# Rounded head selections over stacked high and low fields, a reordered load list and chunk-major arrays in a two-layer CIN kernel

### Which function is being tuned?

```python
# x: (1024, 32, 64) f32; W0: (128, 1024); W1: (128, 2048)
x0 = inputs                     # (b, 32, d)
z0 = einsum('bhd,bmd->bhmd', x0, x0).reshape(b, 1024, d)
out0 = relu(einsum('bcd,oc->bod', z0, W0) + b0)
h = out0[:, :64]                # (b, 64, d)
z1 = einsum('bhd,bmd->bhmd', h, x0).reshape(b, 2048, d)
out1 = relu(einsum('bcd,oc->bod', z1, W1) + b1)
result = sum(concat([out0[:, 64:], out1], axis=1), axis=-1)   # (1024, 192)
```

### What does the change do?

The seven selections of chunk 0 are made from rounded operands: x0 and the selection matrices are loaded twice, on partitions 0 to 31 and 32 to 63; ScalarE rounds both copies of x0 to float32r, VectorE replaces the lower copy by what the rounding left out, and converts the matrices, so that one float32r matmul over 64 rows adds high and low parts. One more warm-up matmul runs first. hpicks is loaded by GpSimd straight into its place. Layer 0 of chunk 1 comes after two groups of layer 1 of chunk 0 instead of one; the order of chunks 2 to 4 comes out as before. SyncE's list is reordered for chunks 3 to 5 (`load_qv(3)` and `spread_h(1)` before `load_au(3)`, `load_qv(4)` before `spread_h(2)` and `load_au(5)`), and ScalarE's list slightly. The arrays in DRAM are stored chunk by chunk, so that four field rows of a chunk are one contiguous stretch of 8 KB, where they were four of 2 KB.

```diff
--- before.py
+++ after.py
@@ -19,10 +19,11 @@
 FIELD_SLOTS = 4
 RING = 4
 HEAD = 3
-WARM_UP = 1
+WARM_UP = 2
 W0_PIECES = [slice(0, 1), slice(1, 3), slice(3, 5)]
 W1_SPLIT = [0, 1, 2, 3]
 LEAD = 3
+HEAD_PLACES = [(0, 2), (1, 0), (1, 2)]
 
 
 
@@ -36,12 +37,11 @@
     items = [(0, 0, 0)]
     for c in range(chunks):
         for i in range(GROUPS):
-            if (c, i) in ((0, 1), (1, 2)):
-                items.append((0, 2 * c + 1, 0))
+            if (c, i) in HEAD_PLACES:
+                items.append((0, HEAD_PLACES.index((c, i)) + 1, 0))
             items.append((1, c, i))
-        ahead = c + LEAD if c else 2
-        if ahead < chunks:
-            items.append((0, ahead, 0))
+        if c > 1 and c + LEAD < chunks or c == 1:
+            items.append((0, c + LEAD, 0))
     return items
 
 
@@ -56,9 +56,9 @@
 L1_PLACE_LOWS = [[0, 0, 0, 0]] * 2 + [[1, 1, 0, 0]] + [[1, 0, 0, 1], [0, 0, 0, 0]] * 4 + [[1, 0, 0, 1], [0, 0, 0, 1], [1, 0, 1, 1], [1, 0, 1, 0], [0, 1, 1, 1]]
 
 
-def build(nc, fields, spread, picks, hpicks, w0, w1, takes, b0, b1, outT):
-    S = fields.shape[1]
-    CHUNKS = S // N
+def build(nc, fields, spread, spread_v, picks, hpicks, w0, w1, takes, b0, b1, outT):
+    CHUNKS = fields.shape[0]
+    S = CHUNKS * N
     BATCH = S // DIM
 
     ORDER = order(CHUNKS)
@@ -108,9 +108,10 @@
 
         staged = [p_sb[:, s].rearrange("p i n -> p (i n)") for s in range(2)]
         staged_w0 = staged[0][:, 0:10 * P].rearrange("p (t s o) -> p t s o", s=2, o=P)
-        x0 = staged[0][0:32, 10 * P:14 * P]
-        picks_sb = staged[1][0:32, 0:7 * P].rearrange("p (t o) -> p t o", o=P)
-        hpicks_sb = staged[1][0:H, 7 * P:11 * P]
+        x0 = staged[0][0:H, 10 * P:14 * P]
+        picks_sb = staged[1][0:H, 0:7 * P].rearrange("p (t o) -> p t o", o=P)
+        x0_r = zl[0:H, 3, 2]
+        picks_r = zl[0:H, 3, 0:2].rearrange("p t n -> p (t n)")[:, 0:7 * P].rearrange("p (t o) -> p t o", o=P)
         w0f = sb("w0f", [P, 5, P])
         w0h = sb("w0h", [P, 5, P], F32R)
         w0l = sb("w0l", [P, 5, P], F32R)
@@ -132,7 +133,10 @@
 
         zeros_ready = sem("zeros_ready")
         x0_loaded = sem("x0_loaded")
+        x0_high_ready = sem("x0_high_ready")
+        x0_low_ready = sem("x0_low_ready")
         picks_loaded = sem("picks_loaded")
+        picks_ready = sem("picks_ready")
         hpicks_loaded = sem("hpicks_loaded")
         w0_loaded = [sem(f"w0_loaded{k}") for k in range(3)]
         a0_picked = sem("a0_picked")
@@ -143,7 +147,6 @@
         u0_copied = sem("u0_copied")
         q0_used = sem("q0_used")
         q0_copied = sem("q0_copied")
-        hpicks_ready = sem("hpicks_ready")
         h0_high_ready = sem("h0_high_ready")
         h0_low_ready = sem("h0_low_ready")
         p0_picked = sem("p0_picked")
@@ -204,21 +207,18 @@
 
         @block.sync
         def _(sp):
-            def cols(c):
-                return bass.ds(c * N, N)
-
-            def q_rows(c):
-                return bass.AP(fields.tensor, c * N, [[0, 16], [4 * S, 8], [S, 4], [1, N]])
+            def load_q(c):
+                rows = bass.AP(fields.tensor, c * 32 * N, [[0, 16], [4 * N, 8], [1, 4 * N]])
+                sp.dma_start(qv[:, fields_of(c), 0:4].rearrange("p j n -> p (j n)"), rows).then_inc(qv_loaded[fields_of(c)], 16)
 
             def load_head(c):
                 if c == 2:
 
                     sp.wait_ge(z_ready, turn[0, 0, 0] + 1)
                     sp.wait_ge(head_pairs_ready, 1)
-                sp.dma_start(au[:, c % 2, 0], spread[0, :, cols(c)]).then_inc(au_loaded[c], 16)
-                sp.dma_start(au[0:PAIRS, c % 2, 1], spread[1, 0:PAIRS, cols(c)]).then_inc(au_loaded[c], 16)
-                sp.dma_start(qv[0:PAIRS, c, 4], spread[2, 0:PAIRS, cols(c)]).then_inc(qv_loaded[c], 16)
-                sp.dma_start(qv[:, c, 0:4], q_rows(c)).then_inc(qv_loaded[c], 16)
+                sp.dma_start(au[:, c % 2, 0], spread[c, :, 0]).then_inc(au_loaded[c], 16)
+                sp.dma_start(au[0:PAIRS, c % 2, 1], spread[c, 0:PAIRS, 1]).then_inc(au_loaded[c], 16)
+                sp.dma_start(qv[0:PAIRS, c, 4], spread_v[c, 0:PAIRS]).then_inc(qv_loaded[c], 16)
 
             def load_w1(i):
                 sp.dma_start(w1f[:, 4 * i:4 * i + 4], w1[:, 4 * i:4 * i + 4]).then_inc(w1_loaded[i], 16)
@@ -231,7 +231,7 @@
                 else:
 
                     sp.wait_ge(au_ready, c - 2 - HEAD + 1)
-                sp.dma_start(au[:, c % 2], spread[0:2, :, cols(c)].rearrange("a p n -> p a n")).then_inc(au_loaded[fields_of(c)], 16)
+                sp.dma_start(au[:, c % 2], spread[c]).then_inc(au_loaded[fields_of(c)], 16)
 
             def load_qv(c):
                 if c >= FIELD_SLOTS:
@@ -240,8 +240,8 @@
                     sp.wait_ge(z_ready, turn[before] + 1)
                     if place_count[before]:
                         sp.wait_ge(place_ready, place_count[before])
-                sp.dma_start(qv[:, fields_of(c), 0:4], q_rows(c)).then_inc(qv_loaded[fields_of(c)], 16)
-                sp.dma_start(qv[:, fields_of(c), 4], spread[2, :, cols(c)]).then_inc(qv_loaded[fields_of(c)], 16)
+                load_q(c)
+                sp.dma_start(qv[:, fields_of(c), 4], spread_v[c]).then_inc(qv_loaded[fields_of(c)], 16)
 
             def spread_h(c):
 
@@ -249,21 +249,26 @@
                 for i in range(4):
                     sp.dma_start(p_sb[:, c % 2, i], h[i:H:4, c % 2].unsqueeze(1).to_broadcast([H // 4, 8, N])).then_inc(p_spread[c % 2][i], 16)
 
-            sp.dma_start(x0, fields[:, cols(0)]).then_inc(x0_loaded, 16)
+            for half in range(2):
+                sp.dma_start(x0[32 * half:32 * half + 32], fields[0]).then_inc(x0_loaded, 16)
             for k, some in enumerate(W0_PIECES):
                 sp.dma_start(staged_w0[:, some], w0[:, some]).then_inc(w0_loaded[k], 16)
-            sp.dma_start(hpicks_sb, hpicks).then_inc(hpicks_loaded, 16)
             load_w1(0)
             load_w1(1)
             load_head(1)
+            load_q(1)
             load_w1(2)
             load_w1(3)
             load_head(2)
+            load_q(2)
+            load_qv(3)
+            spread_h(1)
             load_au(3)
-            spread_h(1)
-            load_qv(3)
             load_au(4)
-            for c in range(CHUNKS - 2):
+            load_qv(4)
+            spread_h(2)
+            load_au(5)
+            for c in range(1, CHUNKS - 2):
                 if c + 5 < CHUNKS:
                     load_au(c + 5)
                 spread_h(c + 2)
@@ -330,6 +335,8 @@
 
             def copy_head_fields():
 
+                act.wait_ge(x0_loaded, 2 * 16)
+                nc.scalar.activation(x0_r, x0, ACT.Copy).then_inc(x0_high_ready, 1)
                 act.wait_ge(a0_picked, 1)
                 nc.scalar.activation(au[:, 0, 0], out1[:], ACT.Copy).then_inc(a0_copied, 1)
                 act.wait_ge(u0_picked, 1)
@@ -361,40 +368,38 @@
 
             act.dma_start(picks_sb, picks).then_inc(picks_loaded, 16)
             copy_head_fields()
-            act.wait_ge(w0f_ready, 3)
-            nc.scalar.activation(w0h[:], w0f[:], ACT.Copy).then_inc(w0h_ready, 1)
-            act.wait_ge(hpicks_loaded, 16)
-            nc.scalar.activation(pair_l[0:H], hpicks_sb, ACT.Copy).then_inc(hpicks_ready, 1)
             act.wait_ge(small_loaded, 3 * 16)
             relu_h(0)
             round_h0()
+            act.wait_ge(w0f_ready, 3)
+            nc.scalar.activation(w0h[:], w0f[:], ACT.Copy).then_inc(w0h_ready, 1)
             sums0(0)
             high_w1(0)
             high_w1(1)
             high_w1(2)
+            high((1, 0, 2))
             high_w1(3)
             relu_h(1)
+            high((1, 0, 3))
             sums0(1)
-            high((1, 0, 2))
-            high((1, 0, 3))
             fetch_p(1, 0)
+            fetch_p(1, 1)
             relu1(0)
-            fetch_p(1, 1)
             high((1, 1, 0))
             relu_h(2)
             fetch(3)
             high((1, 1, 1))
             sums0(2)
             high0(3)
+            high((1, 1, 2))
             fetch(4)
-            high((1, 1, 2))
             high((1, 1, 3))
             fetch_p(2, 0)
             relu_h(3)
             sums0(3)
             high0(4)
+            fetch_p(2, 1)
             high((1, 2, 0))
-            fetch_p(2, 1)
             relu1(1)
             high((1, 2, 1))
             fetch(5)
@@ -430,6 +435,7 @@
         def _(pool):
             for dst, src in ((b0_sb[:], b0), (b1_sb[:], b1), (takes_sb[:], takes)):
                 pool.dma_start(dst, src).then_inc(small_loaded, 16)
+            pool.dma_start(pair_l[0:H], hpicks.bitcast(F32R)).then_inc(hpicks_loaded, 16)
 
             for k, some in enumerate(W0_PIECES):
                 pool.wait_ge(w0_loaded[k], 16)
@@ -511,12 +517,23 @@
                 if item[0] == 0 and item[1] >= HEAD:
                     low_pair(item[1])
 
+            def pair_weights():
+                dve.wait_ge(small_loaded, 3 * 16)
+                dve.wait_ge(w0l_ready, 1)
```

(38 more changed lines are left out.)

### What does the profiler show before the change?

One profiled execution on the slowest core, in us unless ns is written; L12 is line 12 of the kernel. 1 busy time (PEld: TensorE's weight loads), 2 busy tenths in 40 slices (PEclk: granted clock), 3 DMA queues, 4 the chain that ended last, 5 costly groups with the idle time before them and its releaser, 6 DMA issues.

```text
span 290.9 us, 2875 instructions; the slowest of 8 cores (287.1 to 290.9 us)
## 1 busy us (share of the span) xinstructions
PE 269.9 (93%) x902; PEld 172.1 (59%) x902; DVE 233.6 (80%) x188; ACT 224.4 (77%) x446; POOL 228.5 (79%) x84
## 2 busy tenths in 40 slices
PE   7996988987279999999999999999999999999995
PEld 2333334544146576767766776667676767777763
DVE  0224986290499999999989999999999999999870
ACT  2227082767079999999999999999999999898470
POOL 3121817609159899999999999999999999998993
PEclk9998899999689999999999999999999999999999
DMA  4984257598955888888788787889674846060000
GB/s 103 248 228 105 72 121 172 128 242 133 251 147 162 191 216 169 218 181 214 158 222 194 198 195 188 181 197 216 180 192 124 194 122 144 0 149 2 0 0 9
DMA packets 23975, 44.84 MB, mean 154 GB/s; under 512 B 1976, under 2 KB 2296, under 8 KB 23960
## 3 DMA queue, kind: packets, MB, share of 16 engines
q1 hardware_dynamic: 23816, 44.54, 64.3%
q0 software_dynamic: 96, 0.00, 0.1%
q10 hardware_dynamic: 48, 0.11, 0.1%
HBM read 28.82 MB, written 0.10 MB: 99 GB/s over the span
## 4 chain that ended last, share of the span: by engine, by line
PE 72%; POOL 7%; DMA 7%; ACT 6%; DVE 4%; issue 3%; SPq 0%; ACTq 0%; DVEq 0%
PE out L603 20%; PE out L615 14%; PE out L609 13%; PE out L610 13%; POOL zl L450 7%; DMA qv<-spread 5%; PE out L593 4%; ACT zh L296 2%; DVE z L490 1%; DVE z L468 1%; PE p_ps L566 1%; PE p_ps L563 1%; PE out L596 1%; DMA p_sb<-picks 1%; ACT p_ps L329 1%
## 5 line engine op out<-in xcount | busy, mean ns | idle before, releaser
L450 POOL TENSOR_TENSOR zl<-z,zh 128x1536 fp32r<-128x1536 f32 (+2 forms) x69 | 215.6, 3157 | 35.1 <-ACT zh L296 34.3
L490 DVE TENSOR_TENSOR z<-p_ps,qv 128x2048 f32<-128x2048 f32 (+1 forms) x63 | 130.9, 2102 | 2.3 <-ACT p_ps L329 2.3
L296 ACT ACTIVATE zh<-z 128x1536 fp32r<-128x1536 f32 (+2 forms) x69 | 92.1, 1344 | 13.6 <-DVE z L468 7.5
L609 PE MATMUL out<-zh,w1h 128*128 128x512 f32 x197 | 79.2, 402 | 4.5 <-ACT zh L296 2.4
L610 PE MATMUL out<-zh,w1l 128*128 128x512 f32 x197 | 77.1, 391 | 0.0
L615 PE MATMUL out<-zl,w1h 128*128 128x512 f32 x197 | 70.3, 468 | 3.2 <-POOL zl L450 3.1
L603 PE MATMUL out<-z,w1f 128*128 128x512 f32 x118 | 60.1, 608 | 0.0
L615 PEld LDWEIGHTS out<-zl,w1h 128*128 128x128 f32 x197 | 36.3, 188 | 30.5 <-issue 15.3
L609 PEld LDWEIGHTS out<-zh,w1h 128*128 128x128 f32 x197 | 37.0, 188 | 16.0 <-issue 5.4
L610 PEld LDWEIGHTS out<-zh,w1l 128*128 128x128 f32 x197 | 37.0, 188 | 9.0 <-issue 1.0
L468 DVE TENSOR_TENSOR z<-au_ps,qv 128x1536 f32<-128x1536 f32 x13 | 22.8, 1757 | 23.2 <-DMA qv<-spread 12.3
(11 more groups left out here) (67 smaller groups left out, 204.8 us busy)
## 6 DMA issues: line engine op xcount, KB each, us to landing
qv<-fields SPq DMA_DIRECT2D x15, 1024.0 KB, 10.9
p_sb<-h SPq DMA_DIRECT2D x60, 256.0 KB, 4.8
au<-spread SPq DMA_DIRECT2D x13, 512.0 KB, 5.6
qv<-spread SPq DMA_DIRECT2D x13, 256.0 KB, 11.9
w1f<-w SPq DMA_DIRECT2D x4, 256.0 KB, 10.1
p_sb<-w SPq DMA_DIRECT2D x2, 256.0 KB, 6.1
au<-spread SPq DMA_DIRECT2D x2, 256.0 KB
au<-spread SPq DMA_DIRECT2D x2, 80.0 KB
```

The lines of the kernel that those rows point to most:

```text
L296: nc.scalar.activation(zh[:, slot(item), some], z[:, slot(item), some], ACT.Copy).then_inc(zh_ready, 1)
L450: nc.gpsimd.tensor_tensor(zl[:, slot(item), some], z[:, slot(item), some], zh[:, slot(item), some].bitcast(F32), ALU.subtract).then_inc(zl ...
L490: nc.vector.tensor_tensor(z[:, slot(item), 0:n], p.unsqueeze(1).to_broadcast([P, n, N]), q[:, 0:n], ALU.mult).then_inc(z_ready, 1)
L609: nc.tensor.matmul(out, wh[j], zh[:, slot(item), j], start=opens and j == 0, stop=False)
```

### How fast was the old version?

| | us |
|---|---|
| device time, median of 3 (lowest to highest) | 293.33 (292.81 to 294.81) |
| the profiled execution: its device time | 292.68 |
| its span on the slowest core | 290.9 |
| spans of the cores | 287.1 to 290.9 |
| PE (TensorE) busy | 269.9 (93%) |
| VectorE busy | 233.6 (80%) |
| GpSimd busy | 228.5 (79%) |
| ScalarE busy | 224.4 (77%) |

### What did the forecast say?

From 90 us on TensorE was taken as the bound, busy 59.22 of 60 us, so only the first 90 us could be shortened. 293.3 - 6.5 (selections) - 8.5 (chunk 4's load) = 278.3; predicted 278.5 us, range 273.5 to 285.

### Faster or slower?

New time over old: 0.9506, so faster.

| | before | after |
|---|---|---|
| device time, median | 294.07 us | 280.09 us |
| ratio, with 95% interval | | 0.9506 (0.9453 to 0.956) |
| span of the slowest core, profiled execution | 290.9 us | 277.1 us |
| spans of the cores | 287.1 to 290.9 us | 273.8 to 277.1 us |
| PE busy | 269.9 us | 262.1 us |

What follows compares the result with a forecast made beforehand.

Steps and rivals of the forecast that it cites:

- The selections: Head of chunk 0: seven selections in some 3 us instead of 12.3, first contraction starting near 8 us; net 6.5 us earlier.
- What the head gives back: First contraction and some work after it run at the slower clock after a shorter busy stretch, giving back 1 to 2 us.
- The late load: Chunk 4's fields, issued some 20 us earlier: VectorE's 11.4 us wait vanishes; net 8.5 us.
- The clock's part: TensorE between 60 and 80 us: without the wait for chunk 4's fields, about 2 us of clock are won.
- full queues: DMA queues at 0.91 and 1.02: the same bytes in less time bring smaller waits, 1.5 us taken back.
- The feared collision: Queues from 30 to 70 us: earlier load delays chunk 2's h, 296 us; slower by over 1% had chance 0.03.
- the longer contiguous reads: Field loads from DRAM: longer reads may ease the queues a little; nothing was counted for it.
- The sum: Whole kernel: 293.3 - 6.5 - 8.5 = 278.3 us.

### Why was the prediction right on the sum, and where its terms missed?

**The main cause.** Two parts of the change make the whole gain: the seven head selections as one-pass rounded matmuls, and the load of chunk 4's fields issued ahead of chunk 2's spread. Put alone on the kernel before, the first gave a ratio of 0.9679 (9.4 us of 293.3) and the second 0.9745 (7.5 us). Both together, with nothing else changed, gave 0.9511 (14.3 us), and the full change 0.9506. The interval of the early load's ratio is wide (two executions), but the median span of its cores was 282.0 and 282.3 us against 288.5 to 290.3 before. 280.09 us was measured against 278.5 forecast.

**The selections.** The prediction put seven selections at about 3 us in place of 12.3 and the first contraction's end 6.5 us earlier. Measured: 3.3 us for the seven, and that contraction's last matmul ended at 16.48 us in place of 23.15, 6.7 us earlier, on the slowest core. Two steps under this number were wrong and cancelled, which was luck. The contraction was said to start near 8 us; it started at 9.82, since TensorE works its list in order, and all seven selections stand ahead of it. The first of them started at 6.50 us in place of 3.96, 2.5 us later, where 1.8 were estimated for the rounding ahead of it. And the contraction was said to run wholly at the slow clock, which would be 6.8 us (four matmuls at the 1.71 us of one slow float32 selection); it took 5.60 us, less than the 5.85 of before. On four other cores the selections ran at the faster clock, 0.23 us each and 2.0 us for the seven; there the contraction did start near 8 us, and chunk 0 ended at 14.0 to 14.9 us in place of 16.3 to 16.5. The Trainium skill's page FP8 and Floating Point Precision, section TensorE Precision Notes, says that a true float32 matmul makes four passes through the array. The trace agrees: seven in 12.3 us, 1.75 us each, against 0.43 us for a rounded one at the slow clock.

**What the head gives back.** The prediction expected 1 to 2 us lost to a lower clock after the shorter busy stretch. With the selections alone nothing was lost: 6.5 us were won at the end of layer 0 of chunk 0 and 6.8 at chunk 2 (medians of the cores). From the one end to the other seven of the eight cores took 31.5 us, as did six of the eight before, and the granted clock over 20 to 30 us was 0.76 to 0.90 on the cores, against 0.78 to 0.89 before. The full change takes 32.9 to 33.7 us for the same stretch, so its other parts lose 1.4 to 2.2 us there. They move VectorE's products of chunk 2 against GpSimd's subtractions, and the two hold each other up. On the slowest core of the changed kernel (start us, us):

```profile
27.84 0.68 DVE L467 TENSOR_TENSOR h<-au,qv 40x512 f32<-40x512 f32 x1
...
32.84 2.27 DVE L462 TENSOR_TENSOR z<-au,qv 128x2048 f32<-128x2048 f32 x1
35.04 1.76 DVE L467 TENSOR_TENSOR h<-au,qv 40x512 f32<-40x512 f32 x1
```

```profile
32.83 3.43 POOL L449 TENSOR_TENSOR w1l<-w1f,w1h 128x512 fp32r<-128x512 f32 x1 [7.26 <-ACT w1h L367]
36.22 7.32 POOL L456 TENSOR_TENSOR zl<-z,zh 128x1536 fp32r<-128x1536 f32 x2
```

The GpSimd subtraction that took 1.27 us three times before takes 3.43, and 3.43 - 1.27 is about VectorE's 2.27; VectorE's next product of 0.68 us takes 1.76 while GpSimd finishes. TensorE then idles 3.69 us for GpSimd's lows, and its granted clock over 40 to 50 us is 0.83, where it was 1.00 before. The Trainium skill's page SBUF — State Buffer, section Who interferes with whom, says that a VectorE instruction with two SBUF inputs contends with a GpSimd instruction that reads SBUF, and one with at most one SBUF input, outside the two-port performance modes, does not. The trace agrees: `z<-p_ps,qv`, with one input in PSUM, took about 2.2 us beside GpSimd or not. With the selections alone the same product of chunk 2 met no subtraction and took 0.68 us on every core; with the full change it took 1.75 to 3.90 us on every core. On the slowest core with the selections alone:

```profile
34.88 0.68 DVE L469 TENSOR_TENSOR h<-au,qv 40x512 f32<-40x512 f32 x1
```

Rounding W1's fourth quarter earlier (278.5 us), so that GpSimd was free of it, left the idle time at 3.7 us (3.00 and 0.69), because the block moved on to the subtraction behind it. But the granted clock over 40 to 50 us stayed at 1.00, and the stretch took 32.4 us on six of the eight cores. So about half of the loss there went with the lower clock. That the collision makes the rest is argued from these traces and not shown: a kernel that only keeps the two engines apart was not tried.

**The late load.** The load of chunk 4's fields stood in SyncE's list behind the waits of other loads, and the change issues it about 20 us earlier, 12 of them by its place in the list. The prediction read an 11.4 us wait of VectorE and 8 us of TensorE's idle time from one core, added 2 us of clock, took off 1.5 for full queues, and got 8.5 us. The mechanism was right: with only the load moved, the wait shrank to 2.0 us in all, and with the full change it was gone. The clock's part was there too: before, the granted clock over 70 to 90 us was below 1.00 on seven of the eight cores, and with only the load moved it was 1.00 on all eight; no run prices it apart. The size of 8.5 us was too large. The trace of before was of the slowest core, which is the slowest for this very wait: over the eight cores of that execution the wait is 7.5 to 11.4 us. In the median of the cores the early load alone took 6.2 us from the span, and 7.5 us by the ratio, with an interval from 3.8 to 11 us. In the changed kernel, the load put back late (282.8 us) costs only 3.8 us by the ratios, and VectorE waits 4.9 to 6.4 us: there the late load lands in 9.79 us, and in 14.13 with the selections alone. So the other parts of the change shorten the wait that the early load then removes anyway. Which of them does it, the contiguous reads or chunk 3's fields loaded some 27 us earlier, was not tried apart.

**The feared collision.** The rival was that the earlier 1.25 MB would delay chunk 2's h and bring new waits, up to 296 us. It did not come: on the slowest core the DMA share over 40 to 50 and 50 to 60 us rose from 0.84 and 0.57 to 0.93 and 0.81, in time that was free. What was said to count nothing, the longer contiguous reads, is worth little: with the arrays stored row by row again the changed kernel took 281.2 us, 1.2 us more by the ratios, not told from zero.

**The sum.** 6.5 and 8.5 make 15.0 us. The two parts alone sum to 9.4 and 7.5, 16.9, and together give 14.3; the intervals of the single parts are wide enough to hold an exact sum. By the median spans of the profiled executions they are 5.9 and 6.2, against 13.5 together and 12.3 for the full change. Over all executions counted the median spans are 288.4 to 290.7 us before, 281.4 to 282.3 with the selections, 282.0 and 282.3 with the early load and 274.7 to 275.5 with both: some 7 us each and 14 together, so by this measure they add up.

### What carries over to other kernels?

Where one queue's list holds loads with their waits, read at what time each buffer was free and at what time its load was issued: here one load's buffer was free from 39.6 us (the end of VectorE's last product of chunk 0), the load was issued at 60.6 us behind waits of others while the DMA engines had free time, and three lines changed places. When a wait is sized from the page of the slowest core, look at the same wait on the other cores first, as a part of it may be that core's own lot. And a part of a change that seems to do harm or good should be run alone: here everything but the selections and the early load cost 1.4 us by the end of chunk 2 in the medians, gave it back by chunk 4, and was 1.4 us behind again at chunk 5, with a total time that can't be told apart. And where the cores start differently, compare like cores: a median over cores hid a gain of about 1 us.

### What did the runs show that was not expected?

A VectorE product of 40x512 with both inputs in SBUF took 0.68 us alone, and 1.76 and 3.90 us beside a GpSimd subtraction. The kernel before has it as well: 1.75 us for the product at 31.24 us. The profile counts this as busy time of the blocked instruction; no wait shows it, and only the spread of one group's durations gives it away.

The granted clock doesn't tell at which of its two levels TensorE runs in the first microseconds. On the four cores of the changed kernel that took 0.43 us for each rounded selection the granted clock over the first 10 us reads 1.00, and on three of the four that took 0.23 us it reads 0.89 to 0.93. The duration of a matmul of known size shows the level.
